# Contained waits left out and the work order searched anew behind the head, in an eight-core graph network kernel

### What is the reference?

```python
for l in range(2):                                  # x: 64 graphs of 128 x 384, adj: 128 x 128
    m_left, m_right = h @ W_left[l].T, h @ W_right[l].T
    u = (upper triangle of h @ m_left.T, lower of h @ m_right.T) / sqrt(384)
    delta = exp(u) * adj
    attention = delta / (delta.sum(axis=2, keepdims=True) + 1e-10)
    ctx = attention @ (h @ W_lin[l].T + b_lin[l])
    h = relu(layer_norm(ctx, ln_a[l], ln_b[l]))
x = layernorm(x + h)
q, k, v = x @ Wq.T, x @ Wk.T, x @ Wv.T + bv         # 12 heads of 32
a = q @ k.T * 384 ** -0.5 + adj
a = softmax(a), with rows that are all zero masked
x = layernorm(x + (a @ v) @ Wo.T + bo)
```

### Which lines change?

Two things. First, a wait that another wait already contains is no longer written: a wait on a constant or on a weight's split stands only before its first user in the order; a wait that the first of several steps of one graph makes is not repeated by the others; of two semaphores of which one implies the other, only the later one is waited for; several values of one semaphore become the latest of them. `y_half` gains a wait that others had made for it. Second, TIMETABLE has a new order from its seventh line on (the first six lines, the head, are the same), for all engines and the DMA queue. Every step is still there once, and the arithmetic is the same.

```diff
 TIMETABLE (the last lines of it)
-4:o_hi 0:result 0:store 4:o_lo 7:o_low 3:var_out 5:store 7:y0 6:add 6:bn_out 7:add0 3:root_out 7:y1 6:aggr_out 2:store
-3:result 6:var_out 3:store 7:add1 6:root_out 7:bn_out0 7:bn_out1 6:result 7:aggr_out 6:store 4:y 4:add 7:var_out
-4:bn_out 4:aggr_out 7:root_out 7:result1 4:var_out 1:store 7:store1 4:root_out 7:result0 4:result 7:store0 4:store
+5:add 7:add1 5:bn_out 7:bn_out1 5:aggr_out 6:y 7:add0 5:var_out 2:result 7:bn_out0 0:store 4:o_hi 6:add 2:store 4:o_lo
+7:aggr_out 6:bn_out 7:var_out 5:root_out 4:y 7:root_out 5:result 6:aggr_out 4:add 6:var_out 4:bn_out 7:result0
+6:root_out 5:store 7:store0 4:aggr_out 7:result1 4:var_out 6:result 7:store1 4:root_out 4:result 6:store 4:store
...
+        def first_user(*steps):
+            return next(n for n, step in SCHEDULE if step in steps)
...
-            def bank_free(n, use):
-                before = BEFORE[n, use]
-                for took in (act_took, dve_took):
-                    if before in took.order:
-                        pe.wait_ge(took.sem, took.at(*before))
+            def bank_free(n, *uses):
+                before = [BEFORE[n, use] for use in uses if BEFORE[n, use]]
+                by_act = [read for read in before if read in act_took.order and not read[1].startswith(("m", "qk", "xT"))]
+                by_dve = [read for read in before if read not in by_act]
+                if by_act:
+                    pe.wait_ge(act_took.sem, act_took.latest(*by_act))
+                if by_dve:
+                    pe.wait_ge(dve_took.sem, dve_took.latest(*by_dve))
-            def weight_split(n, part):
-                if n < SETS:
+            def weight_split(n, part, *steps):
+                if n == first_user(*steps):
                     pe.wait_ge(weight_ready.sem, weight_ready.at(0, part))
...
             def act_split(l, *graphs):
-                for g in graphs:
-                    if l == 0:
-                        pe.wait_ge(x_hi_ready.sem, x_hi_ready.at(g, "x_hi"))
-                        if g < PAIR:
-                            pe.wait_ge(first_x_lo_ready.sem, first_x_lo_ready.at(g, "first_x_lo"))
-                        else:
-                            pe.wait_ge(x_lo_ready.sem, x_lo_ready.at(g, "x_lo"))
-                    else:
-                        pe.wait_ge(h_ready.sem, h_ready.at(g, "h_lo"))
+                if l == 1:
+                    pe.wait_ge(h_ready.sem, h_ready.latest(*((g, "h_lo") for g in graphs)))
+                elif graphs[0] < PAIR:
+                    pe.wait_ge(first_x_lo_ready.sem, first_x_lo_ready.latest(*((g, "first_x_lo") for g in graphs)))
+                else:
+                    pe.wait_ge(x_lo_ready.sem, x_lo_ready.latest(*((g, "x_lo") for g in graphs)))
...
             def sides_ready(n, l, c):
-                pe.wait_ge(act_took.sem, act_took.at(first(n), f"m{l}_{c}"))
                 pe.wait_ge(dve_took.sem, dve_took.at(first(n), f"m{l}_{c}"))
...
             def direct_product(n):
-                for step in QK_STEPS:
-                    pe.wait_ge(act_took.sem, act_took.at(first(n), step))
-                    pe.wait_ge(dve_took.sem, dve_took.at(first(n), step))
-                for use in FILLS["direct"]:
-                    bank_free(n, use)
+                pe.wait_ge(dve_took.sem, dve_took.latest(*((first(n), step) for step in QK_STEPS)))
+                bank_free(n, *FILLS["direct"])
...
             def y_half(n, k):
                 o_split(pe, n)
+                weight_split(n, FULL[O], f"y{k}")
                 bank_free(n, f"y{k}")
...
             def probabilities(n, k):
                 s = n % SETS
-                stage_free(act, n)
-                if n >= SETS:
+                if k == 0:
+                    stage_free(act, n)
+                if k == 0 and n >= SETS:
                     act.wait_ge(filled.sem, filled.at(n - SETS, "oT"))
...
             def p_hi(n, k):
-                act.wait_ge(min_ready.sem, min_ready.at(n, "min"))
+                if k == 0:
+                    act.wait_ge(min_ready.sem, min_ready.at(n, "min"))
...
             (scores of a third, on VectorE)
-                dve.wait_ge(bias_ready.sem, bias_ready.at(n, "edge_bias"))
-                stage_free(dve, n)
-                if n >= SETS:
+                if k == 0:
+                    dve.wait_ge(bias_ready.sem, bias_ready.at(n, "edge_bias"))
+                    stage_free(dve, n)
+                if k == 0 and n >= SETS:
                     dve.wait_ge(probs_turned[s], turned(n - SETS))
-                dve.wait_ge(filled.sem, filled.at(n, FILLS["direct"][-1]))
+                if k == 0:
+                    dve.wait_ge(filled.sem, filled.at(n, FILLS["direct"][-1]))
```

More of the change, by code:

```diff
@@ L47 @@
 0:w_hi4 0:load_lin0_rows 0:m_1d 0:w_lo4 0:load_w5 3:masks 0:m_hi0_1 1:u_first0 2:m0_0 0:m0_2 1:masks 0:m_hi0_2
[L48 to L105, removed]
-4:scale_hi 3:add 4:turn_p1 0:aggr_out 6:scale_hi 1:root_out 3:bn_out 6:scale_lo 5:add 7:live 7:pT0 7:inverse 4:scale_lo
@@ L112 @@
-4:bn_out 4:aggr_out 7:root_out 7:result1 4:var_out 1:store 7:store1 4:root_out 7:result0 4:result 7:store0 4:store
+0:m_lo0_1 0:load_w9 2:m_hi0_0 2:m0_1 0:m_lo0_2 0:w_hi5 2:m_hi0_1 2:m0_2 0:load_w6 0:load_w7 2:m_hi0_2 0:masks 2:m_lo0_0
+0:w_lo5 2:masks 0:u0 1:u0 0:lin0 0:mask0 0:side0 2:m_lo0_1 1:mask0 0:exp0 1:lin0 0:att0 2:m_lo0_2 1:side0 0:lin_bias0
+0:ctx0 0:w_hi6 0:load_w11 3:u_first0 1:load_x 0:w_lo6 1:exp0 1:edge_bias 0:w_hi9 1:lin_bias0 0:load_cols 0:bn_ctx0
+2:u_first0 1:att0 0:aggr_ctx0 0:load_w8 0:edge_bias 0:load_rows 1:ctx0 1:bn_ctx0 1:aggr_ctx0 0:eps0 0:root_ctx0
@@ new lines @@
+0:load_w10 0:load_w13 1:root_ctx0 0:w_hi7 2:u0 0:spread0 0:scale0 3:u0 1:eps0 2:mask0 0:shift_ctx0 1:spread0 2:lin0
+0:norm0 1:scale0 0:load_w12 2:side0 2:exp0 0:zT 3:mask0 1:shift_ctx0 3:lin0 1:norm0 3:side0 0:w_lo9 2:att0 0:relu
+3:exp0 0:h_hi 1:zT 1:relu 3:att0 1:h_hi 2:lin_bias0 0:w_hi8 3:lin_bias0 2:ctx0 0:w_lo7 3:ctx0 2:bn_ctx0 0:h_lo 1:h_lo
+0:lin1 3:edge_bias 3:bn_ctx0 2:eps0 0:m1_0 2:aggr_ctx0 3:aggr_ctx0 3:root_ctx0 0:m1_1 0:lin_bias1 2:root_ctx0 2:spread0
+2:scale0 3:eps0 3:spread0 3:scale0 2:shift_ctx0 3:shift_ctx0 0:w_hi10 3:load_x 0:w_hi11 0:w_lo8 2:norm0 0:m_hi1_0 2:zT
@@ new lines @@
+4:load_xT 3:norm0 0:m1_2 0:u_first1 0:m_lo1_0 2:relu 0:m_hi1_1 1:u_first1 0:m_hi1_2 0:m_lo1_1 3:zT 0:load_x 1:lin1
+2:h_hi 0:m_lo1_2 3:relu 2:h_lo 1:u1 5:load_xT 0:u1 0:mask1 3:h_hi 1:mask1 0:load_w14 3:h_lo 0:w_hi14 0:side1 5:x_hi
+1:side1 1:lin_bias1 1:exp1 0:exp1 2:lin1 2:m1_0 2:m1_1 4:x_hi 0:att1 1:att1 0:ctx1 4:x_lo 1:ctx1 5:x_lo 6:load_xT
+0:w_lo10 2:m_hi1_0 2:m_hi1_1 0:bn_ctx1 0:w_lo11 0:aggr_ctx1 0:eps1 2:m_lo1_0 0:root_ctx1 0:spread1 4:m0_0 5:load_adj
+1:bn_ctx1 4:m_hi0_0 0:w_lo14 1:aggr_ctx1 0:scale1 1:eps1 1:root_ctx1 0:shift_ctx1 4:m0_1 0:w_hi13 2:m1_2 3:u_first1
@@ new lines @@
+1:spread1 0:norm1 2:load_x 4:load_adj 1:scale1 2:u_first1 2:lin_bias1 4:masks 4:u_first0 4:m_lo0_0 2:m_lo1_1 7:load_xT
+2:m_hi1_2 0:gain 2:m_lo1_2 1:shift_ctx1 2:edge_bias 4:m_hi0_1 0:sum 4:m_lo0_1 4:m0_2 1:norm1 5:u_first0 3:lin1
+4:m_hi0_2 1:gain 3:u1 4:m_lo0_2 0:bn_sum 7:x_hi 4:u0 0:aggr_sum 3:mask1 3:side1 2:u1 2:mask1 6:x_hi 5:masks 1:sum 5:u0
+0:var_sum 0:w_hi12 7:x_lo 3:lin_bias1 5:mask0 4:mask0 3:exp1 6:x_lo 5:lin0 5:lin_bias0 4:lin0 5:side0 1:bn_sum 0:w_lo13
+0:root_sum 2:side1 1:aggr_sum 2:exp1 0:x1 4:side0 5:exp0 6:m0_0 4:exp0 6:m_hi0_0 7:lin0 3:att1 1:var_sum 0:x1_hi 2:att1
@@ new lines @@
+3:ctx1 1:root_sum 1:x1 3:bn_ctx1 1:x1_hi 4:lin_bias0 7:load_adj 2:ctx1 6:m_lo0_0 4:load_x 7:u_first0 2:bn_ctx1 0:x1_lo
+6:m0_1 2:aggr_ctx1 2:eps1 4:att0 4:ctx0 3:aggr_ctx1 1:x1_lo 6:load_adj 0:turn_x 0:w_lo12 4:bn_ctx0 2:root_ctx1
+6:m_hi0_1 3:root_ctx1 6:m_lo0_1 2:spread1 6:m0_2 2:scale1 4:eps0 5:att0 4:aggr_ctx0 2:shift_ctx1 5:ctx0 3:eps1
+5:bn_ctx0 2:norm1 5:eps0 1:turn_x 4:root_ctx0 6:m_hi0_2 4:spread0 5:aggr_ctx0 4:scale0 0:qk0 0:qk1 6:masks 5:load_x
+2:gain 7:lin_bias0 6:u_first0 3:spread1 0:qk_hi0 6:m_lo0_2 5:root_ctx0 4:shift_ctx0 3:scale1 3:shift_ctx1 6:u0 2:sum
@@ new lines @@
+7:masks 4:norm0 3:norm1 7:u0 2:bn_sum 5:spread0 5:scale0 5:shift_ctx0 6:mask0 4:zT 0:qk_hi1 2:aggr_sum 7:mask0 3:gain
+0:qk_lo0 5:norm0 3:sum 2:var_sum 4:relu 0:qk2 7:side0 6:side0 2:root_sum 5:zT 0:qk_lo1 3:bn_sum 7:exp0 4:h_hi 6:exp0
+0:qk_hi2 5:relu 0:qk_lo2 7:att0 2:x1 6:lin0 1:direct 6:lin_bias0 5:h_hi 4:h_lo 1:scores0 7:ctx0 2:x1_hi 3:aggr_sum
+6:att0 3:var_sum 1:scores1 1:scores2 1:probs0 6:ctx0 5:h_lo 3:root_sum 7:bn_ctx0 1:min 1:probs1 4:m1_0 4:m_hi1_0
+2:x1_lo 3:x1 1:probs2 7:eps0 3:x1_hi 1:live 6:bn_ctx0 7:aggr_ctx0 2:turn_x 6:aggr_ctx0 1:residual 4:m1_1 4:m_lo1_0
@@ new lines @@
+4:m_hi1_1 0:residual 6:eps0 1:p_hi0 2:residual 4:u_first1 1:p_hi1 6:root_ctx0 7:root_ctx0 4:m_lo1_1 4:m1_2 3:x1_lo
+4:m_hi1_2 1:p_lo0 1:inverse 5:u_first1 6:spread0 1:v 5:lin1 6:scale0 7:spread0 6:shift_ctx0 4:m_lo1_2 4:u1 6:norm0
+7:scale0 1:prob_scale 1:v_bias 7:shift_ctx0 5:u1 4:mask1 5:edge_bias 5:mask1 4:side1 5:side1 0:direct 3:turn_x
```

(38 more changed lines are left out.)

30 lines of the change are left out of this document (17 added, 13 removed).

### What did one profiled run look like?

One profiled execution on the slowest core, in us unless ns is written; L12 is line 12 of the kernel. 1 busy time (PEld: TensorE's weight loads), 2 busy tenths in 40 slices (PEclk: granted clock), 3 DMA queues, 4 the chain that ended last, 5 costly groups with the idle time before them and its releaser, 6 DMA issues.

```text
span 186.0 us, 6310 instructions; the slowest of 8 cores (183.1 to 186.0 us)
## 1 busy us (share of the span) xinstructions
PE 168.3 (90%) x2313; PEld 127.8 (69%) x2313; DVE 147.6 (79%) x513; ACT 129.2 (69%) x394; POOL 118.9 (64%) x167
## 2 busy tenths in 40 slices
PE   5299999999999999999999999999988887998770
...
DVE  0264569873378877797789989999999999999893
...
GB/s 105 260 294 240 279 276 145 65 151 2 231 167 4 2 4 0 112 117 0 5 42 67 82 0 5 85 172 149 68 4 117 130 201 124 34 58 62 4 169 169
DMA packets 32782, 19.55 MB, mean 105 GB/s; under 512 B 26352, under 2 KB 31216, under 8 KB 32752
## 3 DMA queue, kind: packets, MB, share of 16 engines
...
## 4 chain that ended last, share of the span: by engine, by line
PE 50%; DVE 31%; issue 9%; DMA 3%; ACT 2%; POOL 1%; SPq 1%; POOLq 0%; DVEq 0%; ACTq 0%
PE psum L566 34%; DVE scores_or_probsT L1157 7%; PE psum L673 4%; PE psum L684 3%; DMA input_or_hT<-xT_dram 3%; DVE minus_min L1167 2%; PE psum L615 2%; DVE qkT L1013 2%; DVE prob_scale_halves L1199 1%; DVE sidesT_lo L1013 1%; ACT input_or_hT L899 1%; PE psum L753 1%; DVE v L1031 1%; DVE z L1137 1%; DVE x L1227 1%
## 5 line engine op out<-in xcount | busy, mean ns | idle before, releaser
L919 ACT ACTIVATE probs<-scores_or_probsT,minus_max 128x128 f32<-128x128 f32 x96 | 37.1, 391 | 0.1
L566 PE MATMUL psum<-actT_hi,w_sides_hi 128*128 128x256 f16 x132 | 36.0, 273 | 0.1
L566 PE MATMUL psum<-actT_lo,w_sides_hi 128*128 128x256 f16 x132 | 36.0, 273 | 0.0
L566 PE MATMUL psum<-actT_hi,w_sides_lo 128*128 128x256 f16 x132 | 36.0, 273 | 0.0
L835 ACT ACTIVATE sidesT_hi<-psum 128x512 f16<-128x512 f32 x24 | 14.1, 593 | 18.1 <-PE psum L566 15.2
L566 PE MATMUL psum<-x1T,w_sides_hi 128*128 128x256 f16 x144 | 24.0, 273 | 1.1 <-issue 0.7
L1013 DVE TENSOR_TENSOR sidesT_lo<-psum,sidesT_hi 128x512 f16<-128x512 f32 x24 | 16.2, 684 | 9.4 <-ACT sidesT_hi L835 9.3
L1366 POOL TENSOR_TENSOR scores_or_probsT<-probs,scores_or_probsT 128x512 f16<-128x512 f32 x18 | 21.5, 1201 | 0.4 <-ACT scores_or_probsT L970 0.4
L1157 DVE CUSTOM_DVE_ANT_0 scores_or_probsT<-psum,edge_bias 128x128 f32<-128x128 f32 x96 | 21.3, 282 | 0.0
L566 PE MATMUL psum<-x1T,w_sides_lo 128*128 128x256 f16 x72 | 19.6, 273 | 0.0
L919 ACT ACTIVATION_READ_ACCUMULATOR probs<-scores_or_probsT,minus_max 128x1 f32 x96 | 18.4, 191 | 0.0
(11 more groups left out here) (128 smaller groups left out, 491.6 us busy)
## 6 DMA issues: line engine op xcount, KB each, us to landing
...
```

The costliest lines, as they stand in the source:

```text
L566: last = pe.matmul(to, lhs(lh, t), rhs(rh, t), start=(t == 0 and k == 0), stop=(t == HC - 1 and k == 2))
L919: last = act.activation(probs[s][:, h, :], scores_or_probsT[s][:, h, :], ACT.Exp, bias=minus_max[s][:, h:h + 1], scale=-1.0, accum_out=row ...
```

### How long did it take before?

| what | before |
|---|---|
| median of 3 runs (lowest to highest) | 187.87 us (187.68 to 188.0) |
| the profiled execution's own time | 188.03 us |
| span of the profiled core, first to last instruction | 186.0 us |
| spans of the eight cores | 183.1 to 186.0 us |
| TensorE (PE) busy | 168.3 us, 90% |
| VectorE (DVE) busy | 147.6 us, 79% |
| ScalarE (ACT) busy | 129.2 us, 69% |
| GpSimd (POOL) busy | 118.9 us, 64% |
| chain that ended last, by engine | PE 50%, DVE 31%, issue 9%, DMA 3% |
| DMA, mean over the span | 105 GB/s |

### What did the forecast say?

TensorE was taken to bound the kernel until about 120 us, TensorE and VectorE together behind that. From 187.9 us, 0.3 us for the waits and 0.9 us for the order gave 186.7 us, range 185.0 to 188.3 us.

### What happened to the run time?

Run time went down by 1.2%.

The changed kernel takes 185.63 us in the median (184.54 to 186.72) against 187.89 us (187.68 to 188.0); the ratio is 0.9875, with a 95% interval of 0.9838 to 0.9912. Timed again in a later session it took 185.51 us (185.22 to 185.85), ratio 0.9873 (0.9852 to 0.9894). It is faster by 2.3 us, and both intervals lie clear of 1.

A forecast was written before the change was run, and what follows sets the result against it.

The forecast's parts named there:

- TensorE bounds the kernel to about 120 us: Whole kernel: TensorE bounds until about 120 us, TensorE and VectorE together behind; 6.2 us of PE idle winnable from 120 to 180 us.
- The order wins 0.9 us: Between 120 and 180 us: the new order wins a seventh of 6.2 us of PE idle, 0.9 us.
- The waits win 0.3 us: All removed waits: mostly met long before, costing only idle put down to issue at single places; 0.3 us together.
- ten waits in a row: At the direct product: it loses about ten waits in a row, eight times; counted within 0.3 us for all waits.
- VectorE's work has to move ahead of 120 us: Behind 120 us VectorE is busy 29.93 of 30 and 21.74 of 22 us, so moving PE work alone brings little.
- The single gap of 1.6 us: PE's wait for the add on VectorE: the longest single gap that an order can close, 1.6 us.
- The head and the end: First 12 us and last 6 us: 5.65 and 5.34 us of PE idle, neither of which should give much.
- The way to slower: From 12 to 120 us PE starved once, or VectorE's graphs 4 to 7 later: 189.2 us; chance of slower 0.22.

### Why was the prediction right, and which term was mis-sized?

The main cause of the 2.3 us is the new order of the last third, from TensorE's 1600th matmul (about 135 us) to its last: 44.41 us before, 41.51 us after, in the medians of the cores. On cores whose clock stayed up it is 43.2 to 44.1 us before, 42.0 to 42.1 us with the new order and the old waits, and 41.5 us with the new order and the new waits. So there the order gives about 1.4 us, and the waits that went a further 0.5 us; they give another 0.5 us from the 200th to the 1000th matmul. In the time of the slowest core the order alone, with the old waits, took 0.9951 of the time before; the waits alone, in the old order, 1.0037; both together 0.9873 to 0.9875. At 188 us, the order alone gives 0.9 us, and taking the waits out of the new order a further 1.4 us (0.9951 - 0.9875 = 0.0076; 0.4 to 2.4 us by the intervals). The two parts don't add up in this time. From the 200th matmul to the end, at full clock, they nearly do: 159.3 us before, 158.3 with the order alone, 158.2 with the waits alone (on the one core that had neither an extra gap nor a fall of the clock), 157.2 with both.

Point by point:

- **TensorE bounds the kernel to about 120 us, both engines behind that, and the gain comes from behind 120 us.** Right. With the old order up to that point and the new one behind it, the stretch behind the 1600th matmul took 41.50 us, as in the changed kernel; with the new order up to that point and the old one behind it, it took 43.0 to 43.8 us on the cores of one die.
- **The order wins 0.9 us, a seventh of TensorE's 6.2 us of idle time between 120 and 180 us.** Right in size for the order alone (0.5% of 188 us in the time, 1.0 us at full clock). The source is right too: from the 1600th matmul to the last TensorE idled 6.1 to 6.9 us before and 5.1 us with the order alone, at full clock. But no row gave the seventh, so that the size came out is luck.
- **The waits win 0.3 us, since they were met long before and are no charge on every step.** This is the step that failed, as a term mis-sized by a factor of four to five. In the new order they are worth 1.4 us in the time and 1.1 us at full clock. Tripling TensorE's waits in the changed kernel, all of the added ones met, raised the time by 3.0 us; at full clock 351 added waits behind the 200th matmul cost 1.9 us. The idle rows that the term was read from can't show this cost. PE was "busy" in 40.0 of 40.0 us from 40 to 80 us in both kernels, while the same 800 matmuls of the new order took 66.91 us with the old waits and 66.46 without them, 7 ns for each of 62. In the late stretch the number of waits doesn't explain it: 82 added met waits cost 0.1 us there, but the old waits, 19 more on TensorE, cost 0.5 us. In the old order the waits are worth nothing in the time, so no price per wait would have served by itself. (The direct product had ten waits in a row in the code and keeps two or three, so it loses seven or eight and not ten.)
- **VectorE's work has to move ahead of 120 us.** It did, but it isn't shown as the cause. The median core had 85.7 us of it done by 120 us before and 87.1 after. But the kernel with the old first half and the new second half had only 84.5 us done by then, and its late stretch was as short as that of the changed kernel. By the 1600th matmul it was 100.7 us before, 101.5 after, 101.6 with the order alone and 101.2 with the old first half: moving 0.5 to 0.9 us ahead of that mark went with a shorter late stretch each time.
- **The single gap of 1.6 us that an order can close.** It went, but PE now waits 1.2 us twice for VectorE at the direct product. Net of that, TensorE idles 1.2 us less in the late stretch (6.25 us before, 5.07 after in the medians). VectorE, full behind 120 us, shows no wait for TensorE there on any of the eight cores of the first profiled execution. On the slowest core it waited 0.9 and 0.2 us for it before.
- **The head and the end give nothing.** Nearly right: the end, from the last matmul to the last store, became 0.49 us longer.
- **The way to slower, a starved TensorE between 12 and 120 us.** It didn't come: PE idles 0.04 us from 80 to 120 us on the slowest core, where it was 0.36. The two kernels that joined one half of each order show that the danger is real, as the seam alone cost 1.5 to 2.0 us.

The clock takes part, but isn't the cause, as the gain is 2.1 us on cores at full clock. In the kernel before, four of eight profiled cores ran at half clock for 3.4 us between 153 and 159 us, on core 1 1.4 us after the end of PE's idle gap of 1.6 us; a core with the fall needed 44.8 to 45.0 us behind the 1600th matmul, one without it 43.2 to 44.1. The changed kernel's first profiled execution has no such fall; in its second two cores had a granted clock of 0.81 from about 160.6 us for 19 us, at 0.9 us each, and the ratio was the same.

The Trainium skill, "Perfetto Trace Analysis", section "Identifying Dependency Chains", says that an instruction that waits for several engines may have semaphore instructions put in front of it. The trace agrees: a core records 517 semaphore instructions before and 291 after, and the difference is the whole of the 226 instructions by which the recorded program shrank. The Trainium skill's page "Advanced Engine Details and Errata", section "Sequencer Loop", has other engine instructions read and queued while a control instruction is carried out. From that one could expect a met wait to hide behind the matmuls that run. Here it doesn't hide in full: 172 more of them in a stretch in which TensorE was full made it about 1.1 us longer. The measurement decides.

What stays open: why taking the waits out of the old order left three cores with gaps of 0.4 to 1.2 us put down to issue and six with a fall of the clock, and what the gap put down to issue at the product of probabilities and values of graphs 6 and 7 is. That gap, 0.6 to 1.2 us in the kernel before, follows TensorE's old waits, but which of them was not tried, and it is the candidate for the 0.5 us that those waits cost in the late stretch. That all of the waits that went were met isn't shown either; it holds for the added ones alone.
